# Head 2's projections behind head 0's gather, and the first maxima's rows among its transfers

## The diff under test

Head 2's projections move from step -4 to step -1, behind head 0's first maxima in every engine's order, and its factors and its mixing from steps -3 to 0 into steps 0 and 1 (two factors each). GpSimd's scaling of them begins one step later. The first maxima's rows are issued ahead of the transfers of head 0's block 3. The transfers of head 1 come two steps later, those of head 2 one step later. TensorE gets a product of 256 columns, whose result nobody reads, in each of steps -8 to -1.

```diff
--- before.py
+++ after.py
@@ -66,6 +66,11 @@
     return other, other + 1
 
 
+EARLY_BASES = 2
+
+LATE_BASE = -1
+
+
 def nm_at(t):
 
     n = (t + 3) // 4
@@ -74,8 +79,10 @@
 
 def base_at(t):
 
+    if t == LATE_BASE:
+        return EARLY_BASES
     k = (t + 36) // T
-    return k if (t + 36) % T == 0 and 2 <= k < H else None
+    return k if (t + 36) % T == 0 and EARLY_BASES < k < H else None
 
 
 def factor_at(t):
@@ -83,8 +90,7 @@
     k, at = divmod(t + 41, T)
     if 3 <= k < H and at in FACTOR_STEPS:
         return k, FACTOR_STEPS.index(at)
-    k, at = divmod(t + 35, T)
-    return (k, at) if k == 2 and at < LV else None
+    return None
 
 
 def sum_at(t):
@@ -102,7 +108,6 @@
 
 FACTOR_STEPS = (0, 3, 4, 7)
 FIRST_STEP, LAST_STEP = -LEAD, STEPS + 2
-EARLY_BASES = 2
 
 
 def ring_table():
@@ -125,7 +130,7 @@
 
 
 def ring_of_base(k):
-    t = T * k - 36
+    t = T * k - 36 if k > EARLY_BASES else LATE_BASE
     return k if k < EARLY_BASES else RING[t] + (nm_at(t) is not None)
 
 
@@ -421,12 +426,14 @@
 
             sp.wait_ge(parts_ready, V)
             for b in range(NB):
+                if b == NB - 1:
+                    maxima_rows(0)
                 queries(sp, 0, b, gq[0][b])
                 first_keys(sp, b)
 
             for t in range(FIRST_STEP, LAST_STEP):
 
-                k, at = divmod(t + 20, T)
+                k, at = divmod(t + (18 if t < T - 8 else 19 if t < 2 * T - 8 else 20), T)
                 if 1 <= k < H:
                     if at in (0, 2, 3, 8):
                         b = (0, 2, 3, 8).index(at)
@@ -439,7 +446,7 @@
                             sp.wait_ge(b_made, SCORES[T * (k - 1) - 1] + BT)
                         keys(sp, k, at - 4, gk[k % 2])
                 n, at = divmod(t + 2, BT)
-                if at == 0 and 0 <= n < H * NB:
+                if at == 0 and 1 <= n < H * NB:
                     maxima_rows(n)
                 k, at = divmod(t - 19, T)
                 if at == 0 and 0 <= k < H - 1:
@@ -591,7 +598,7 @@
                 if t == STEPS - 8:
                     biased(2)
                     biased(3)
-                k, at = divmod(t + 32, T)
+                k, at = divmod(t + (31 if t < T else 32), T)
                 if 2 <= k < H:
                     if at < LV // 2:
                         scale_factor(k, 2 * at)
@@ -744,7 +751,12 @@
                     if c == 3:
                         if factor_at(t) is not None:
                             factor(*factor_at(t))
-                        if base_at(t - 3) is not None:
+                        if t == LATE_BASE + 1:
+                            mixed(EARLY_BASES)
+                        if t in (LATE_BASE + 1, LATE_BASE + 2):
+                            for v in range(LV // 2):
+                                factor(EARLY_BASES, LV // 2 * (t - LATE_BASE - 1) + v)
+                        if t > LATE_BASE + 3 and base_at(t - 3) is not None:
                             mixed(base_at(t - 3))
                         k, at = divmod(t + 26, T)
                         if at == 0 and 2 <= k < H:
@@ -957,6 +969,8 @@
                     base_product(base_at(t))
                 if last_sum_at(t) is not None:
                     last_sum(last_sum_at(t))
+                if t < 0:
+                    pe.matmul(PV[:, 0:QB // 2], ident[:], xT[:, 0:QB // 2], start=True, stop=True, skip_group_check=True)
                 if t == WO_AT:
                     output(0)
                 if t == TURN_AT:
```

## The program it belongs to

```python
x = x + attention(layernorm(x))     # S = 2048, E = 128, H = 16, D = 8
x = x + experts(layernorm(x))       # 8 experts of 512 hidden units
# in attention:
scores = einsum('bhqd,bhkd->bhqk', q, k) / sqrt(8)
mask = einsum('hnqk,hn->hqk', dp[:, :, None, None] ** abs(t_q - t_k), softmax(mix))
probs = softmax(scores * mask[None], axis=-1)
out = einsum('bhqk,bhkd->bhqd', probs, v)
# in experts:
gate = probs * keep                 # probs = softmax(x @ Wr + br), kept while cum < 0.8
y = einsum('bte,beth->bth', gate, relu(x @ W1 + b1) @ W2 + b2)
```

## Where the time went without the edit

| what | before |
|---|---|
| median of 3 runs | 1004.31 us (1000.65 to 1004.52) |
| profiled execution, its own time | 1002.84 us |
| span of that execution | 1001.0 us |
| TensorE busy | 952.6 us, 95% |
| VectorE, ScalarE busy | 827.2 us, 833.2 us, 83% each |
| GpSimd busy | 411.3 us, 41% |
| three filler products of 512 columns ahead of the loop | 2.84 us |
| mean exponential of 128x512, x1024 | 600 ns |

### One profiled run, no edit

How to read it: one execution, slowest core, us unless ns; L and a number is a source line. 1 busy time by engine, 2 the same in 40 slices (tenths; PEclk the granted TensorE clock), 3 DMA queues, 4 the chain that set the end, 5 groups by cost and what they waited for, 6 DMA issues and landing times.

```text
span 1001.0 us, 19174 instructions
## 1 busy us (share of the span) xinstructions
PE 952.6 (95%) x6660; PEld 527.9 (53%) x6660; DVE 827.2 (83%) x1496; ACT 833.2 (83%) x1590; POOL 411.3 (41%) x568
## 2 busy tenths in 40 slices
PE   2769999999999999999999999999999999999998
PEld 1435454444444454444444444545454378787786
DVE  5768898888888898888888888889798668888875
ACT  4338988989898888989898988888788788898986
POOL 0644444543445444543435454444117304233222
PEclk9858999999999999999999999999999999999999
DMA  3473636262534536352635436354830041405050
GB/s 101 107 151 63 120 65 121 64 119 58 113 81 85 114 62 130 65 104 61 123 68 98 101 66 127 69 112 126 145 128 7 24 66 32 90 17 96 1 96 10
DMA packets 35297, 84.70 MB, mean 85 GB/s; under 512 B 10769, under 2 KB 19857, under 8 KB 28993
## 3 DMA queue, kind: packets, MB, share of 16 engines
q1 hardware_dynamic: 34072, 82.51, 40.6%
q10 hardware_dynamic: 1128, 0.97, 0.3%
HBM read 15.98 MB, written 1.11 MB: 17 GB/s over the span
## 4 chain that ended last, share of the span: by engine, by line
PE 82%; DVE 6%; ACT 6%; issue 3%; DMA 2%; SPq 1%; POOL 0%; ACTq 0%; DVEq 0%; POOLq 0%
PE PV L894 26%; PE B L861 21%; PE A L826 13%; PE B L872 3%; ACT probs L742 3%; PE A L1002 2%; PE B L1002 2%; PE A L1004 2%; PE B L1004 2%; PE A L1003 2%; PE B L1003 2%; PE B L797 2%; PE B L971 1%; PE B L954 1%; ACT hH_t L764 1%
## 5 line engine op out<-in xcount | busy, mean ns | idle before, releaser
L742 ACT ACTIVATE probs<-B 128x512 f32<-128x512 f32 x1024 | 533.2, 600 | 65.6 <-PE B L861 64.8
L1154 DVE TENSOR_REDUCE mx<-A 128x1 f32<-128x1024 f32 x256 | 313.5, 1224 | 107.8 <-PE A L826 106.2
L861 PE MATMUL B<-stageQ,stageK 50*128 50x512 f32 (+2 forms) x1280 | 371.1, 397 | 9.7 <-issue 7.0
L826 PE MATMUL A<-stageK,stageQ 48*128 48x512 f32 (+2 forms) x1536 | 316.6, 383 | 5.6 <-DVE mx L1166 2.8
L861 PEld LDWEIGHTS B<-stageQ,stageK 50*128 50x128 f32 x1280 | 189.5, 191 | 181.5 <-ACT probs L742 110.8
L1161 DVE TENSOR_REDUCE mx<-A 128x1 f32<-128x896 f32 x256 | 276.5, 1080 | 0.0
L894 PE MATMUL PV<-probs,vh 128*32 128x512 f32 x2048 | 275.2, 610 | 0.0
L826 PEld LDWEIGHTS A<-stageK,stageQ 48*128 48x128 f32 x1536 | 190.7, 193 | 29.7 <-DVE mx L1166 5.8
L529 POOL CAST nmp<-nm 128x4 fp32r<-128x4 f32 x64 | 11.9, 186 | 388.9 <-DVE nm L1173 388.9
L872 PE MATMUL B<-ident,dm 64*128 64x64 f32 x512 | 121.5, 237 | 6.0 <-ACT parts L664 4.2
L504 POOL TENSOR_TENSOR parts<-parts 128x512 fp32r<-128x512 f32 x76 | 95.7, 1285 | 25.1 <-ACT parts L685 25.1
(11 more groups left out here) (159 smaller groups left out, 964.5 us busy)
## 6 DMA issues: line engine op xcount, KB each, us to landing
stageK<-parts SPq DMA_DIRECT2D x60, 320.0 KB, 5.4
stageQ<-parts SPq DMA_DIRECT2D x64, 256.0 KB, 3.5
stageK<-parts SPq DMA_DIRECT2D x60, 160.0 KB, 5.7
stageQ<-parts SPq DMA_DIRECT2D x64, 128.0 KB, 3.5
stageQ<-parts SPq DMA_DIRECT2D x64, 64.0 KB, 3.1
stageQ<-nmT SPq DMA_DIRECT2D x256, 4.0 KB
parts<-in_w SPq DMA_DIRECT2D x2, 2048.0 KB, 9.4
gates_a<-scratch SPq DMA_DIRECT2D x2, 1536.0 KB, 15.2
```

Of the source, the lines that this page charges most:

```text
L742: act.activation(probs[:, (BT * t + c) % PROBS, :], B[e % BRING][:, :], ACT.Exp)\
L826: return pe.matmul(out_, query_rows(k, i, v, DOT, P * r, P), key_rows(k, j, v, DOT, c0, cn), start=True, stop=True, skip_group_check=True)
L861: return pe.matmul(out_, key_rows(k, j, v, SHIFTED, P * r, P), query_rows(k, i, v, SHIFTED, c0, cn), start=True, stop=True, skip_group_che ...
L1154: dve.tensor_reduce(mx[:, n % 2, r, 0:1], A[0][:, :], AX.X, ALU.max).then_inc(a_free, 1)
```

## A guess before measuring

TensorE was taken to bound the kernel from head 0's first score to the end (95% of the span). The terms 4.1 - 0.5 + 1.5, about 5 us saved, gave 999.2 us, range 995 to 1002.5.

## Measured

The kernel needs nearly the same time, 0.37% more.

The kernel became a little slower: 1006.13 us (median of 19 runs, 1002.82 to 1011.87) beside 1003.32 us before (19 runs, 999.11 to 1006.41). The ratio is 1.0037, with a 95% interval of 1.0022 to 1.0051, so about 3.7 us by the ratio (the two medians are 2.8 us apart). The prediction said 999.2 us, some 5 us faster, and its range ended at 1002.5 us.

The account below looks back on a forecast made before the run.

Parts of the forecast that it names:

- The step that failed: From head 0's first score to the end, TensorE sets the time, so a microsecond saved before it comes off one for one.
- the earlier first exponential: At step 0, the first exponential begins at about 64.1 us, where it began at 68.2: 4.1 us saved.
- The early maxima's rows: In the opening, rows sent at about 53.3 us arrive before the lookahead products end (60.4); head 0's gather sets the start.
- The fillers: Small products in steps -8 to -1 may hold TensorE's clock; half speed in steps 0 to 3 cost 4 us, 1.5 counted.
- ScalarE's crowding in steps 0 and 1: Head 2's factors (1.93 us for three) and 0.70 us mixing fall into steps 0 and 1; 0.5 us charged.
- The strongest way to slower: Late maxima stall the sync queue, fillers lengthen eight lookahead steps 0.5 us each, ScalarE delays steps 0, 1: 1007 us; slower 0.03.
- The forecast of about 5 us less: Whole kernel: 4.1 - 0.5 + 1.5, about 5 us less, giving 999.2 us; chance of faster 0.52.

## Afterwards

### Why the prediction was wrong

- **The main cause.** The change made head 2's gather (the copying of its projected rows into `stageK` and `stageQ`) start later. The sync queue, which issues both these transfers and the row maxima that TensorE needs, had little time to spare, and served both too late for step 24. TensorE paused for 2.8 us and then ran at half clock to about 150.5 us; the stretch from head 3's projections (step 12, at 16 steps to a head) to head 4's (step 28) grew from 45.5 to 52.0 us. With head 2's scaling and transfers put back on their earlier steps and all else as changed, the stretch took 45.4 us, and the kernel 996.72 us beside 1003.2 before the change (0.9948, 0.9926 to 0.9970). With head 2's transfers alone one step later in the kernel before, it took 52.6 us (1.0051, 1.0028 to 1.0073). With nothing but eight unhurried transfers (head 0's sums and outputs) moved behind the rows of step 24 in the changed kernel, it took 45.4 us (0.9980, 0.9957 to 1.0003). Each stretch is read from one profiled execution of its kernel.
- **The step that failed** was that a microsecond saved ahead of head 0's first score comes off the end one for one, because TensorE sets the time from there on. The forecast summed the opening alone: 4.1 us from the earlier first exponential, 0.5 us charged for ScalarE, 1.5 us for the clock. The same change moved head 2's scaling and its transfers one step later, and this stood in the sum at nothing, without a reason. Their first reader is 11 steps behind them; but what counted was how full the queue is that carries them. The 6.5 us lost there are more than the whole forecast gain.
- **Not only one step late.** GpSimd's last piece of work on head 2's rows moved by one step in the program and by 5.9 us in time (100.42 to 106.33), since it came to stand behind a shift that waits for VectorE. Putting the transfers back without the scaling therefore brought the stretch only to 49.8 us, with two shorter pauses, and 1.0011 (0.9984 to 1.0038).
- **The early maxima's rows: right in the main.** The forecast had the first maxima's rows sent at about 53.3 us, where the sync queue comes to the last block of head 0's transfers, and the gather of head 0, landed at about 63.3 us, setting the start. The rows left at 53.74, the projections ran at 63.76, and the first exponential began at 64.44 for 64.1 forecast, 3.8 us earlier than before for 4.1 forecast.
- **The fillers: the 1.5 us are not shown.** The forecast counted on the small products of 256 columns in steps -8 to -1 to help with the clock. It fell to 0.50 all the same: near 44.7 us in the changed kernel (44.7 to 47.7 us in five profiles with the fillers), near 43.3 us in the kernel before, near 44.4 us with the fillers taken out. It rose near 61.8 us, when the lookahead products, the fillers and the moved projections had filled TensorE for some 15 us, and fell again near 65 us, when TensorE had stood for about half of the time since 62 us. Such a rise is in all five profiles with the fillers and the late projections, between 60.0 and 62.4 us, and not in the one without the fillers. It came where TensorE had little to do. The clock came back for good at about 82.3 us, later than the 80.9 us before. With the fillers taken out of the changed kernel, head 3's projections began at 102.4 us, within the 100.4 to 103.5 us of the profiles that have them.
- **ScalarE's crowding in steps 0 and 1: somewhat more than charged.** The forecast charged 0.5 us for head 2's factors and mixing. The first exponential was 3.8 us early and the first value products 2.9 us (70.23 for 73.12), so it took about 0.9 us. Together with the clock's later return this left 1.2 us of the 3.8 at step 12.
- **The strongest way to slower** that I named had the early rows stall the sync queue and the fillers stretch the lookahead steps. The queue did wait there, for 1.4 us (52.31 to 53.74), but the gather still landed about when it was forecast; and a filler took about 1.2 us at half clock, but in part it filled time in which TensorE otherwise stood (28% of the time from 48 to 56 us without the fillers). The fault was in the same queue, but 80 us later. That 1007 us was named there and 1006.13 measured is luck: none of the three mechanisms made the loss.
- **The forecast of about 5 us less** is near what the kernel gives with the later stretch mended, 5.2 us by the ratio (0.9948), but not by the forecast's sum. Head 3's projections began at 104.1 and 105.9 us in the two profiles with the old opening and at 101.9 us in the mean of the five with the new one, so the opening is worth about 3 us, an estimate from seven executions. With the 6.5 us lost behind it that makes about 3.4 us slower, beside 3.7 by the ratio. Where the mended kernel's other 2 us come from no profile shows: its profiled execution took 1001.29 us, the third slowest of its 11.

The Trainium skill, page "DMA: Bandwidth & Descriptors", section "Issuing engines are not separate DMA queues", calls the sequencer's time to initiate a transfer usually small beside the transfer itself. For a single transfer the traces agree: a block's first query transfer took the queue 0.62 us (median) and landed after 3.5 us. But 44 transfers filled 32.8 us of the sync queue without a pause, and this sum decided the result.

### What to carry to other kernels

When a change moves work "one step later, it has slack", look at the in-order queues that carry it and add up their busy time from there to the next deadline: the full queue here handed the microseconds of a late start on to whatever stood in it last, which was something else's data. And look at what a moved instruction comes to stand behind, on its own engine and in its queue: one step in the program was more than two in time for GpSimd's last part (5.9 us, at 2.7 us a step). Where a queue is full, try first to move the transfers that nobody waits for behind those that have a deadline.

### What the runs showed of the hardware

- A pause of 2.8 us of a TensorE that had been busy almost without a break for 50 us cost another 3.7 us in clock: the granted clock was still 1.00 in the pause, fell to 0.50 just after work began anew, and stayed there for some 10 us of dense work. A shorter pause was not always cheaper: behind one of 1.96 us (the kernel before with head 2's transfers one step later) the clock was at 0.50 for 13.6 us, behind one of 1.25 us (head 2's transfers put back alone) for 6.8 us, and behind one of 0.63 us in that same kernel it stayed at 1.00. The Trainium skill, page "TensorE: Matmul & The Clock Gate", section "Part 1: The HAM clock gate (the "warmup" mystery)", says that the gate has just two levels, full and half; the windows here agree, with 1.00 and 0.50, and mixed values only where a window spans a change.
- The same opening did not take the same time in all executions. Head 3's projections began at 100.4, 100.5, 102.4, 102.9 and 103.5 us in five kernels that share it, and in the fastest the clock came back within the window from 76 to 80 us, which shows 0.86, for 0.50 there in the kernel after the change. In the two kernels with the old opening they began at 104.1 and 105.9 us. So the gain of this opening, which ends at half clock, has a spread of some 3 us that one profile does not show.
- Near 700 us, where the feed-forward weights (2048 KB) are loaded beside the gathers, the maxima's rows landed late in the profiled execution before the change (the chain there):

```profile
700.90 6.08 DMA stageQ<-nmT
```

  This pause was in the profiles of the six variants of these kernels too, with 6.8 to 8.8 us of waiting for the DMA, and not in that of the changed kernel. Whether it comes less often there, or that execution merely missed it, stays open.
